# Layer 2 experts: all of the shared units' work and the diagonals placed behind the last expert group

**Profiler page.** How to read it: one execution, slowest core, us unless ns; L and a number is a source line. 1 busy time by engine, 2 the same in 40 slices (tenths; PEclk the granted TensorE clock), 3 DMA queues, 4 the chain that set the end, 5 groups by cost and what they waited for, 6 DMA issues and landing times. The chain is left out here.

```text
span 2345.4 us, 52405 instructions
## 1 busy us (share of the span) xinstructions
PE 1947.4 (83%) x21291; PEld 1337.4 (57%) x21293; DVE 1215.0 (52%) x3208; ACT 836.7 (36%) x1973; POOL 477.9 (20%) x544
## 2 busy tenths in 40 slices
PE   7994779997999896765999999999998798569568
PEld 3542654565677563543666666666766665336445
DVE  6656541433564346734466666666665147242541
ACT  1012321221552222223576577576665022300120
POOL 0002320321000333741221221221220027500200
PEclk9997999996999997877899999999998897769679
DMA  4000000441500516751010010010000146540000
GB/s 158 0 0 14 1 5 1 135 169 41 216 1 3 166 50 197 258 187 39 21 39 21 21 39 21 21 39 21 21 21 3 36 149 226 185 121 1 10 7 18
DMA packets 55235, 157.39 MB, mean 67 GB/s; under 512 B 12803, under 2 KB 29785, under 8 KB 50726
## 3 DMA queue, kind: packets, MB, share of 16 engines
q1 hardware_dynamic: 43014, 126.74, 16.0%
q0 software_dynamic: 9888, 25.20, 3.3%
q10 hardware_dynamic: 2096, 2.10, 0.4%
HBM read 115.36 MB, written 40.48 MB: 66 GB/s over the span
## 5 line engine op out<-in xcount | busy, mean ns | idle before, releaser
L2165 PE MATMUL l_heads_ps_p<-xnT,l_heads_w 128*128 128x512 f32 x512 | 253.3, 620 | 8.6 <-DMA l_heads_w<-in_l_w_heads 8.6
L2565 DVE SCALAR_TENSOR_TENSOR l_heads_taps<-l_heads_padded,l_heads_conv,l_heads_taps 128x1024 f32<-128x1024 f32 x144 | 182.8, 1279 | 9.3 <-ACT l_heads_taps L2391 8.6
L2165 PEld LDWEIGHTS l_heads_ps_p<-xnT,l_heads_w 128*128 128x128 f32 x512 | 88.4, 191 | 79.9 <-issue 63.8
L206 PE MATMUL norm_turn<-zeros,ident 128*128 128x512 f32 x120 | 68.0, 724 | 58.2 <-PEq L60 58.2
L2740 POOL TENSOR_TENSOR l_heads_e<-l2a_table,l_heads_row 128x512 f32<-128x512 f32 x32 | 33.4, 1043 | 387.5 <-DVE l_heads_first L2576 382.3
L197 ACT ACT_TABLE_LOAD x10 | 12.8, 1283 | 248.1 <-PEq L60 248.1
L578 POOL TENSOR_TENSOR l_qkv_by_sin<-l_qkv_raw,l_qkv_angle 128x512 f32<-128x512 f32 (+1 forms) x16 | 23.2, 1451 | 317.4 <-ACT l_qkv_raw L566 314.1
L379 PE MATMUL l_ffn_a_ps_w<-l_ffn_a_term,ident 128*128 128x512 f32 x240 | 77.0, 474 | 8.9 <-DVE l_ffn_a_term L477 8.9
L206 PEld LDWEIGHTS norm_turn<-zeros,ident 128*128 128x128 f32 x120 | 26.9, 234 | 93.8 <-issue 93.8
L2391 ACT ACTIVATE l_heads_taps<-l_heads_ps_p,l_heads_conv 128x512 f32<-128x512 f32 x96 | 76.1, 793 | 0.0
L2390 ACT COPY l_heads_padded<-l_heads_ps_p 128x512 f32<-128x512 f32 x96 | 56.6, 590 | 50.2 <-PE l_heads_ps_p L2165 50.1
(11 more groups left out here) (692 smaller groups left out, 4886.9 us busy)
## 6 DMA issues: line engine op xcount, KB each, us to landing
l_results<-zeros SPq DMA_DIRECT2D x24, 512.0 KB, 6.2
l_ffn_a_w_in<-in_l_in_w SPq DMA_DIRECT2D x8, 1536.0 KB, 9.7
l_ffn_b_w_in<-in_l_in_w SPq DMA_DIRECT2D x8, 1536.0 KB, 14.7
l_heads_w<-in_l_w_heads SPq DMA_DIRECT2D x16, 512.0 KB
l_heads_row<-l_rows SPq DMA_DIRECT2D x16, 512.0 KB, 5.0
l_ffn_a_w_out<-in_l_out_w SPq DMA_DIRECT2D x8, 768.0 KB, 6.0
l_ffn_a_w_in<-l_results SPq DMA_DIRECT2D x8, 768.0 KB, 8.0
l_ffn_b_w_out<-in_l_out_w SPq DMA_DIRECT2D x8, 768.0 KB, 16.2
```

The costliest lines, as they stand in the source:

```text
L206: pe.matmul(turn[:, i % KC, (i // KC) % HALVES, :], core.ident[:], core.zeros[:, 0:HALF], start=True, stop=True)
L2165: mm = pe.matmul(ps_p[half][:], w[b][:, which, c, :], core.xnT[:, c, half * HALF:(half + 1) * HALF], start=(c == 0), stop=(c == KC - 1))
L2565: dve.scalar_tensor_tensor(out=taps[which][:], in0=padded[which][:, :, j:j + SEQ], scalar=conv[p % 2][:, which, j:j + 1], in1=taps[which][ ...
```

**Timings so far.**

| quantity | before |
|---|---|
| median of 3 runs | 2354.2 us |
| profiled execution: its own time / its span | 2347.18 us / 2345.4 us |
| busy share of the span: TensorE, VectorE, ScalarE, GpSimd | 83%, 52%, 36%, 20% |
| first call of the stage: first router product to last sum | 907.4 us to 1058.5 us |
| granted TensorE clock, 907 to 942 us | 0.88 |
| granted TensorE clock, 1012 to 1030 us, 1030 to 1044 us, 1044 to 1060 us | 0.78, 0.50, 0.82 |
| DMA share and rate, 982 to 992 us | 1.01, 326 GB/s |

**Computes.**

```python
scores = jax.nn.softmax(xf @ gate_w.T, axis=-1)
topk_w, topk_idx = jax.lax.top_k(scores, K)            # K = 6 of E = 64
...                                                    # token lists of CAP = 64 for each expert
gx = xp[buf_tok]
gu = jnp.einsum('ech,ehi->eci', gx, gate_up_proj)
g, u = jnp.split(gu, 2, axis=-1)
hid = jax.nn.silu(g) * u
eo = jnp.einsum('eci,eih->ech', hid, down_proj) * buf_w[..., None]
routed = jnp.zeros((T + 1, h), x.dtype).at[buf_tok.reshape(-1)].add(eo.reshape(-1, h))[:T]
shared = jax.nn.silu(xf @ shared_gate_w.T) * (xf @ shared_up_w.T) @ shared_down_w.T
return (routed + shared).reshape(b, s, h)
```

**Change tried.** TensorE computes the four shared units and their four outputs after the last group's down products, and only then the diagonal sums. ScalarE writes the activated gate straight into `shared_hidden` and the other factor into a `shared_up` that now holds all units; both follow its last copies of expert outputs, and the diagonals follow them. The product of the two moves from GpSimd to VectorE. VectorE adds all shared outputs to `core.x` before its first sum over the rows read back.

```diff
@@ GpSimd
-            shared(0)
-            shared(1)
             pool.wait_ge(xn_stored, 16)
-            take(0, range(PAIRS - 1))
-            shared(2)
-            take(0, range(PAIRS - 1, PAIRS))
-            shared(3)
+            take(0)
             take(1)
@@ TensorE
-            def shared(s):
+            def shared(s, j):
                 h, u = s // SHARED2, s % SHARED2
                 if s >= 2:
-                    pe.wait_ge(shared_taken, s - 1)
...
+                    pe.wait_ge(shared_taken, 2 * (s - 2) + j + 1)
...
             def shared_out_of(n):
                 pe.wait_ge(shared_ready, SHARED2 * (n // 2 + 1))
-                if n >= 2:
+                if n < 2:
+                    pe.wait_ge(eo_ready, 2 * (GROUPS - 1) + n + 1)
+                else:
                     pe.wait_ge(shared_added, n - 1)
...
-            pe.wait_ge(held.shared_loaded, 32)
-            shared(0)
             pe.wait_ge(chosen_ready, 1)
...
-            shared(1)
-            index_first(range(2))
-            shared(2)
-            index_first(range(2, PAIRS))
-            shared(3)
-            shared_out_of(0)
-            shared_out_of(1)
+            index_first(range(PAIRS))
             index(1)
             turn_i(1)
-            pe.wait_ge(shared_taken, UNITS)
             turn_x(0)
-            shared_out_of(2)
             for g in range(GROUPS):
...
-                if g == 0:
-                    shared_out_of(3)
                 if g + 1 < GROUPS:
                     turn_x(g + 1)
-                if g == 0:
-                    pe.wait_ge(shared_added, TILES // 2)
                 down(g)
+            pe.wait_ge(held.shared_loaded, 32)
+            pe.wait_ge(hidden_ready, 2 * GROUPS)
+            for s in range(UNITS):
+                shared(s, 0)
+                shared(s, 1)
+            for n in range(TILES // 2):
+                shared_out_of(n)
@@ ScalarE: the loop over the units moves from before take_x(0) to behind the groups
-                if g == TOP2:
-                    act.wait_ge(weights_ready, 1)
-                    ...
+            for s in range(UNITS):
+                h, u = s // SHARED2, s % SHARED2
+                at = slice(h * HALF, (h + 1) * HALF)
+                banks = shared_banks[s % 2]
+                act.wait_ge(shared_filled, 2 * s + 1)
+                act.activation(shared_hidden[:, u, at], banks[0][0:F2, :], ACT.Silu).then_inc(shared_taken, 1)
+                act.wait_ge(shared_filled, 2 * s + 2)
+                act.copy(shared_up[:, u, at], banks[1][0:F2, :]).then_inc(shared_taken, 1)
+            act.wait_ge(weights_ready, 1)
+            for n, i in enumerate(BY_PE):
+                for k in range(TOP2):
+                    act.activation(diagonal[:, n, k, :], core.ident[:], ACT.Copy, scale=weight[:, i, k:k + 1])\
+                        .then_inc(diagonal_ready, 1)
@@ VectorE: add_shared(0) to add_shared(3) leave the first steps and group 0
+            for s in range(UNITS):
+                h, u = s // SHARED2, s % SHARED2
+                at = slice(h * HALF, (h + 1) * HALF)
+                dve.wait_ge(shared_taken, 2 * (s + 1))
+                dve.tensor_tensor(shared_hidden[:, u, at], shared_hidden[:, u, at], shared_up[:, u, at], ALU.mult)\
+                    .then_inc(shared_ready, 1)
+            for n in range(TILES // 2):
+                add_shared(n)
...
+            dve.wait_ge(shared_added, TILES // 2)
             done = 0
```

More of the change, by code:

```diff
@@ L2832, in l2_experts_stage @@
         router, shared_in, shared_out = held.router, held.shared_in, held.shared_out
-        shared_gate = [st.sb(f"shared_gate{i}", [F2, HALF]) for i in range(2)]
-        shared_up = [st.sb(f"shared_up{i}", [F2, HALF]) for i in range(2)]
         shared_hidden = st.sb("shared_hidden", [F2, SHARED2, TOKENS])
+        shared_up = st.sb("shared_up", [F2, SHARED2, TOKENS])
         bank_l = st.ps("bank_l", [P, HALF])
@@ L2861, in l2_experts_stage @@
         shared_filled = st.sem("shared_filled")
-        shared_gated = st.sem("shared_gated")
         shared_taken = st.sem("shared_taken")
@@ L2978, in _ @@
         def _(pe):
-            def shared(s):
+            def shared(s, j):
                 h, u = s // SHARED2, s % SHARED2
                 if s >= 2:
-                    pe.wait_ge(shared_taken, s - 1)
[L2983 to L2986, removed]
+                    pe.wait_ge(shared_taken, 2 * (s - 2) + j + 1)
+                bank = shared_banks[s % 2][j]
+                for c in range(KC):
+                    mm = pe.matmul(bank[0:F2, :], shared_in[:, u, c, j, :], core.xnT[:, c, h * HALF:(h + 1) * HALF],
+                                   start=(c == 0), stop=(c == KC - 1))
                 mm.then_inc(shared_filled, 1)
@@ L3130, in _ @@
                                accum_out=total[:, i:i + 1]).then_inc(exp_done, 1)
[L3131 to L3138, removed]
             def take_x(g):
@@ L3274, in _ @@
                 one_hot(1, q)
-            add_shared(0)
             locate(1)
-            for q in range(PAIRS // 2):
+            for q in range(PAIRS):
                 one_hot(2, q)
[L3279 to L3282, removed]
             for g in range(GROUPS):
@@ L3291, in _ @@
                     locate(g + 2)
-                if g == 0:
-                    add_shared(3)
                 if g + 3 < GROUPS:
```

**Effect.** The edit hardly moved the run time (+0.49%).

The changed kernel takes 2367.67 us (median of 35 runs, 2353.72 to 2382.68) against 2354.72 us for the kernel before (median of 35 runs beside them, 2345.54 to 2365.31). The ratio is 1.0049, with a 95% interval of 1.0037 to 1.0062: slower by 11.5 us (9 to 15).

A forecast was written before the change was run, and what follows sets the result against it. Each call was bounded by list building, then GpSimd's gathers and scatters, then the wait for stored rows. A later end less 3.5 us at the start gave about 4 us per call: 2354.2 plus 8 less 1, 2361 us, range 2353 to 2369.

The forecast's parts named there:

- The shared work is 21.8 us and VectorE waits for all of it.: Call's end: first products 14.6 us and outputs 7.2 us on TensorE, all finished before VectorE's sums start.
- The extra 1 us for a slow clock: Call's end: about 1 us added to the shared work for TensorE's slow clock after idling.
- The sums need 15.3 us after that, without their wait of 2.5 us for TensorE.: Call's end: VectorE's sums start near 1051, need some 15.3 us and end at 1066.3.
- the prediction's tail of 38.8 us: First call's end: last products near 1027.5, last sum at 1066.3, 7.5 to 8 us later than before.
- The diagonals give 2.2 us per call.: Last group: 5.37 us leaves ScalarE ahead of the activations, so last products end near 1027.5 instead of 1029.7.
- The start gives back 3.5 us per call, since the gathers behind it move along.: Call's start: group 0's last gather comes about 3 us earlier, up products follow; 3.5 us kept after a colder TensorE.
- 1 us less for contention on GpSimd.: Whole kernel: 1 us subtracted from the forecast for contention that goes away on GpSimd.
- The rival, a slow TensorE at the start: Call's start: without shared products between its steps TensorE is slow, and that costs; posed after the traces, no chance given.

The follow-up runs named there:

- the sums first: Changed kernel with VectorE's twelve sums over tiles 0 and 1 ahead of its four additions of shared outputs; 1.0030 to the kernel before.
- the products also at the start: Changed kernel, TensorE also computing four units' first products and two tile pairs' outputs again in their old places, into unread banks; 1.0045 to the kernel before.

**Why the prediction was right in direction and short in size.**

The main cause of the measured slowdown is the tail. From the last expert products to the last sum it was 28.8 and 29.2 us in the two calls before, and is 38.0 and 38.4 us after: 9.2 us per call, 18.4 us in all. TensorE has 20.8 us of shared products and outputs there, where the rows read back were awaited for only 12.6 to 13.0 us. Runs show that it is this: with the shared units left out of the changed kernel the tail was 29.5 and 30.0 us and the time 22 us lower (17 to 27); with only the 7.1 us of shared outputs behind the groups, and the diagonals, the tail was 29.9 and 30.0 us and the time 3.3 us below the kernel before (0.9986). Moving the diagonals alone, with the shared units in their old place, made the kernel 6.6 us faster (0.9972). All together it is 11.5 us slower. The forecast, 2361 us with 2353 to 2369 as the range, had the way right and the median of 2367.67 just inside, with three of its terms off in both directions.

Point by point:

- "The shared work is 21.8 us and VectorE waits for all of it." Right: 20.8 us, with VectorE's first sum 21.6 us after the last expert products. The extra 1 us for a slow clock wasn't needed: the first products followed the expert products directly, the granted clock was 1.00 throughout (1024.90 to 1047.70), and the first unit took 3.67 us, the others 3.60.
- "The sums need 15.3 us after that, without their wait of 2.5 us for TensorE." The rows of the kernel before don't give this number: from 1042.27 to 1058.45 are 16.2 us, and less 2.5 that is 13.7. They took 16.4 us (1048.46 to 1064.91). So the prediction's tail of 38.8 us (1027.5 to 1066.3) lies near the measured 38.0 partly by luck: its start of the sums was 2 us too late, its time for them 1.1 us too short. The wait for TensorE that was to go away came back at the end as 2.79 us for tile 7. Tiles 6 and 7 are loaded only when VectorE has done its first twelve sums, TensorE idled 6.67 us for them, and ran its next products at a lower clock (0.61 over 1059.50 to 1064.90). The Trainium skill, TensorE: Matmul & The Clock Gate, section "Why this matters for your kernels", says that a long enough idle gap between bursts of matmuls sends the clock back to its lower level. The trace agrees with that: the granted clock was 0.50 for the first 2 us after the gap, and tile 7's products took 4.91 us against 2.86 us in the kernel before. Of VectorE's wait of 2.79 us, about 2 us are this difference, by estimate.
- "The diagonals give 2.2 us per call." Right in mechanism, too small: the last group took 6.6 us in both calls, against 10.3 and 11.8 before, and the run with the diagonals alone gave 6.6 us in two calls, 3.3 each (1.8 to 4.8). The last down products also became fast again (1.95 us for 3.68), which the sum had left out.
- "The start gives back 3.5 us per call, since the gathers behind it move along." This term is mis-sized as far as the runs can tell. The gathers of group 0 did come 3.2 us earlier in the first call, but the next gathers don't follow them: the first gather of group 2 comes 2.8 to 3.1 us after the end of group 0's up products in every trace. These products began 3.5 and 2.7 us earlier in the two calls and ended 0.9 and 3.2 us earlier, since in the first call they took 5.39 us in place of 2.82 (in the second 4.11 in place of 4.62). Up to the start of group 7's up products the changed kernel gained 3.4 and 1.6 us. Over more kernels it is less: the six calls without shared work at the start (changed kernel, the one without shared units, the one with the sums first) took 108.6 to 113.9 us up to there, mean 111.8; the four with all of it at the start (the kernel before, and with the diagonals moved) took 112.0 to 115.1, mean 113.3. That is 1.5 us per call, with the calls of one kind up to 5.3 us apart. The times say about the same: the changed kernel without shared units is 4 us faster than the kernel with only the diagonals moved, 2 us per call, but the interval (-1 to 9 for both calls) also holds the 7 us predicted. So 1.5 to 2 us is the best value, and 3.5 isn't ruled out.
- "1 us less for contention on GpSimd." Nothing in the runs shows it apart.

With the measured terms the sum per call is 9.2 (tail) - 4.4 (last group, 11.0 to 6.6) - 1.5 (start) = 3.3 us, 6.6 us for both, below the 9 to 15 us measured. If the start gives nothing, it is 9.6. So the terms put right make the sum smaller than the 7 us predicted, and why the kernel lost more stays open. The same remainder shows when the shared units are left out: 22 us by the times, 16.9 by the tails. It isn't located: the calls' middles, and the code outside them, differ by several microseconds from profile to profile, and a profile is one draw.

The rival, a slow TensorE at the start, isn't the main cause: that slow start is in the kernel without the shared units too, which was 10.6 us faster than the kernel before. It does explain why in the first call so little of the early start was left at the end of group 0's up products.

**What to carry to other kernels.**

Work may be put into a wait up to the wait's length and not beyond it; here about 13 us were free, 7 us made the tail longer by under 1 us, and 21 us by 9. Measure that length from the event that starts it, before the move, and split the work so that only the fitting part goes there. A gain at the start of a pipeline counts only as far as the next stage that doesn't follow it, so find what the next groups' gathers wait for, and look for the gain again two or three groups later, in more than one call, before adding it to the sum.

**What the runs showed of the hardware.**

After the waits of 3.5 to 7 us in the windows below TensorE's next products ran at the lower clock for a part of their time or all of it, and long work ahead of the wait didn't prevent that. Three kernels' windows, with the columns named in the first line (the clock is the one before the DMA share). The changed kernel: its group 0 up products, the shared work of the tail, the stretch in which TensorE waits for tile 7, and the products for tile 7. Ahead of the first of these the wait wasn't a single one: from 917.00 to 943.80 us TensorE was busy 6.62 of 26.80 us at a clock of 0.50.

```profile
core 0: us, PE busy (x) PEld busy (x) DVE busy (x) ACT busy (x) POOL busy (x), PEclk, DMA share, GB/s
...
945.00:951.00 6.00, 5.96 (x60) 4.65 (x64) 0.53 (x2) 1.86 (x3) 0.00 (x0) 0.50 0.08 22
1024.90:1047.70 22.80, 22.77 (x81) 12.63 (x82) 4.83 (x7) 11.13 (x28) 5.22 (x5) 1.00 0.63 242
...
1052.90:1059.50 6.60, 0.00 (x0) 0.00 (x0) 6.56 (x18) 0.00 (x0) 0.00 (x0) 0.80 0.67 238
...
1059.50:1064.90 5.40, 4.91 (x12) 3.68 (x12) 2.47 (x6) 0.00 (x0) 0.00 (x0) 0.61 0.00 0
```

The kernel with the products also at the start: 27 us almost full, then the waits, then the up products.

```profile
908.20:935.20 27.00, 26.82 (x152) 15.76 (x152) 18.10 (x65) 4.19 (x18) 9.30 (x13) 0.87 0.98 307
935.20:942.20 7.00, 2.41 (x18) 1.71 (x9) 6.08 (x15) 0.51 (x2) 4.28 (x4) 0.65 0.36 111
942.20:950.20 8.00, 7.29 (x79) 5.78 (x80) 1.63 (x9) 3.09 (x6) 0.01 (x1) 0.66 0.23 57
```

The kernel with the sums first: TensorE's wait of 3.5 us for VectorE, and the outputs after it.

```profile
1047.20:1050.70 3.50, 0.00 (x1) 0.03 (x1) 3.47 (x9) 2.42 (x9) 0.00 (x0) 1.00 0.82 336
1050.70:1055.70 5.00, 5.00 (x16) 4.07 (x16) 1.14 (x2) 0.00 (x0) 0.00 (x0) 0.66 0.87 316
```

1.00 is 2.4 GHz and 0.50 is 1.2 GHz, so 0.66 is a stretch at both levels. In the last case the clock was still full while TensorE waited and fell only when the outputs had come (0.50 from 1051.70 to 1053.70). In the other two it fell within the wait: it was 0.80 on average in the changed kernel's wait for tile 7, and in the kernel with the products also at the start 0.66 in the microsecond from 937.00, the second of the wait, and 0.50 in the next. Either way the price showed in the work behind the wait: 5.38 us for outputs that took 3.62 at the full clock, and 4.91 us in place of 2.86.
